# A pre-norm transformer layer: the row maxima are split by VectorE instead of GpSimd, and the jobs beside the scores are placed anew

**Profile.** One profiled execution on the slowest core, in us unless ns is written; L12 is line 12 of the kernel. 1 busy time (PEld: TensorE's weight loads), 2 busy tenths in 40 slices (PEclk: granted clock), 3 DMA queues, 4 the chain that ended last, 5 costly groups with the idle time before them and its releaser, 6 DMA issues.

```text
span 235.7 us, 4846 instructions
## 1 busy us (share of the span) xinstructions
PE 201.8 (86%) x1534; PEld 110.9 (47%) x1534; DVE 165.9 (70%) x354; ACT 126.6 (54%) x250; POOL 107.2 (45%) x207
## 2 busy tenths in 40 slices
PE   6866997689499989797999897989988999997595
PEld 2331642245255445444845464437544654552384
DVE  2458899475487798866699797686777987620773
ACT  8337227366284575753636757636475574646040
POOL 7765227989232656732316568322152442234300
PEclk9999999999999999999999999999999999999999
DMA  6806740306611303073051130750511000010001
GB/s 170 290 4 154 179 74 0 136 1 195 83 51 23 71 3 137 20 206 52 8 113 42 29 136 0 200 73 2 113 40 33 2 5 1 0 49 0 0 0 47
DMA packets 16787, 16.16 MB, mean 69 GB/s; under 512 B 1889, under 2 KB 15425, under 8 KB 16769
## 3 DMA queue, kind: packets, MB, share of 16 engines
q1 hardware_dynamic: 16769, 15.93, 27.2%
HBM read 8.59 MB, written 6.95 MB: 66 GB/s over the span
## 4 chain that ended last, share of the span: by engine, by line
PE 49%; DVE 12%; DMA 12%; POOL 9%; issue 7%; ACT 6%; SPq 2%; POOLq 1%; ACTq 0%; DVEq 0%
PE o L234 11%; PE st L220 8%; DMA kx<-k_scr 8%; PE nat L207 7%; DVE m_row L486 5%; PE misc L286 4%; PE nat L202 4%; PE misc L261 3%; PE misc L294 3%; DMA k_scr<-parts 3%; ACT pT L749 3%; PE nat L394 2%; ACT parts L772 2%; SPq L1013 1%; POOL xn L942 1%
## 5 line engine op out<-in xcount | busy, mean ns | idle before, releaser
L486 DVE TENSOR_REDUCE m_row<-nat 128x1 f32<-128x512 f32 (+3 forms) x176 | 104.3, 634 | 21.4 <-PE nat L207 19.8
L749 ACT ACTIVATE pT<-st 128x512 f32<-128x512 f32 x160 | 89.7, 593 | 45.5 <-PE st L220 44.8
L220 PE MATMUL st<-qx,kx 128*128 128x512 bf16 (+3 forms) x256 | 60.9, 301 | 4.2 <-ACT pT L749 3.1
L207 PE MATMUL nat<-kx,qx 128*128 128x512 bf16 (+3 forms) x256 | 62.5, 299 | 0.0
L910 POOL TENSOR_SCALAR_AFFINE_SELECT pT<-pT 128x512 f32<-128x512 f32 (+1 forms) x80 | 41.7, 544 | 39.2 <-ACT pT L749 39.2
L202 PE MATMUL nat<-mask,ident 128*128 128x128 bf16 (+2 forms) x176 | 43.0, 244 | 9.2 <-DMA kx<-k_scr 5.6
L234 PE MATMUL o<-pT,v_aug 128*32 128x256 f32 (+3 forms) x512 | 38.1, 436 | 2.0 <-POOL pT L910 1.9
L220 PEld LDWEIGHTS st<-qx,kx 128*128 128x128 bf16 x256 | 21.6, 97 | 26.3 <-ACT pT L749 13.1
L202 PEld LDWEIGHTS nat<-mask,ident 128*128 128x128 bf16 x176 | 17.1, 97 | 27.8 <-issue 9.4
L207 PEld LDWEIGHTS nat<-kx,qx 128*128 128x128 bf16 x256 | 23.7, 98 | 10.3 <-issue 2.7
L234 PEld LDWEIGHTS o<-pT,v_aug 128*32 128x32 f32 x512 | 14.2, 109 | 24.2 <-issue 16.6
(11 more groups left out here) (99 smaller groups left out, 203.8 us busy)
## 6 DMA issues: line engine op xcount, KB each, us to landing
qx<-q_scr SPq DMA_DIRECT2D x9, 192.0 KB
kx<-k_scr SPq DMA_DIRECT2D x9, 192.0 KB
q_scr<-parts SPq DMA_DIRECT2D x3, 384.0 KB, 2.4
k_scr<-parts SPq DMA_DIRECT2D x3, 384.0 KB, 2.7
qx<-q_scr SPq DMA_DIRECT2D x3, 384.0 KB
kx<-k_scr SPq DMA_DIRECT2D x3, 384.0 KB
x_sb<-in_x SPq DMA_DIRECT2D x1, 768.0 KB, 7.7
q_scr<-parts SPq DMA_DIRECT2D x3, 256.0 KB, 2.5
```

The costliest lines, as they stand in the source:

```text
L207: mm = pe.matmul(o3[:, a, :], qx[:, h, P * j:P * j + P], kx[:, h, 0:w], start=False, stop=True, skip_group_check=True)
L220: mm = pe.matmul(st_b[ST_SEQ[g * NS + i]][:, c:c + T - P * kb], kx[:, h, P * kb:P * kb + P], qx[:, h, P * kb:T], start=True, stop=True)
L486: dve.reduce_max(m_row[:, g % 2, NB * a0 + j:NB * (a0 + n - 1) + j + 1:NB], nat_b[NAT_SEQ[g * NN + i]][:, 0:n * w].rearrange("p (a k) -> p ...
L749: act.activation(pT[:, g % 2, i, 0:w], st_b[ST_SEQ[g * NS + i]][:, 0:w], ACT.Exp, scale=SCALE).then_inc(exp_done, 1)
```

**Old kernel.**

| what | value |
|---|---|
| time, median of 3 (lowest to highest) | 238.45 us (238.41 to 239.41) |
| the profiled execution: time, span | 237.48 us, 235.7 us |
| TensorE matmul busy | 201.8 us, 86% |
| VectorE busy | 165.9 us, 70% |
| ScalarE busy | 126.6 us, 54% |
| GpSimd busy | 107.2 us, 45% |
| chain that ended last, share of the span | PE 49%, DVE 12%, DMA 12%, POOL 9%, ACT 6% |

**Computes.**

```python
def _layernorm(x, axis=-1, eps=1e-05):
    m = jnp.mean(x, axis=axis, keepdims=True)
    v = jnp.var(x, axis=axis, keepdims=True)
    return (x - m) / jnp.sqrt(v + eps)
...
        Q = X @ W_q.T
        K = X @ W_k.T
        V = X @ W_v.T
        ...
        Qr = _rope(Qh, cos, sin)
        Kr = _rope(Kh, cos, sin)
        scores = jnp.einsum('bhqd,bhkd->bhqk', Qr, Kr) * DH ** (-0.5)
        causal = jnp.triu(jnp.ones((t, t), dtype=bool), 1)
        neg = jnp.finfo(scores.dtype).min
        scores = jnp.where(causal[None, None], neg, scores)
        pattern = jax.nn.softmax(scores, axis=-1)
        heads = jnp.einsum('bhqk,bhkd->bhqd', pattern, Vh)
        out = heads.transpose(0, 2, 1, 3).reshape(b, t, d)
        return out @ W_o.T
...
        gate = jnp.einsum('bsd,hd->bsh', x, wg)
        up = jnp.einsum('bsd,hd->bsh', x, wu)
        h = jax.nn.silu(gate) * up
        return jnp.einsum('bsh,dh->bsd', h, wd)
    x = L0_attn_X
    x = x + _L0_attn_ref(_layernorm(x, axis=-1), L0_attn_W_q, L0_attn_W_k, L0_attn_W_v, L0_attn_W_o)
    x = x + _L0_ffn_ref(_layernorm(x, axis=-1), L0_ffn_w_gate, L0_ffn_w_up, L0_ffn_w_down)
    return x
```

**Change tried.** The four small operations that split the maxima of a group (copy, subtract, copy, subtract, each 128x16) leave GpSimd's list and join VectorE's: three directly behind the last maximum of the group (p 10), the fourth (M_AT 11) behind the first maximum of the next group. VectorE's own wait for the splits ahead of the first maximum goes. The tables PE_AT, DVE_AT, POOL_ORDER and ACT_AT get new entries: no job is added or dropped, but most stand at other positions.

```diff
--- before.py
+++ after.py
@@ -55,6 +55,8 @@
 PV_ORDER = (0, 1, 3, 2)
 MAX_AT = 2
 
+M_AT = (10, 10, 10, 11)
+
 
 def turned_at(p):
 
@@ -64,20 +66,20 @@
 
 
 
-PE_AT = {"q": (0, 0), "q_swap": (0, 4), "k": (0, 6), "k_swap": (0, 10), "w_o": (1, 4), "xn2_T": (2, 2), "gate0":
-         (2, 4), "up0": (2, 6), "gate1": (2, 8), "up1": (2, 8), "gate2": (3, 0), "up2": (3, 1), "down0": (3, 4),
-         "down1": (3, 5), "down2": (3, 5), "down3": (3, 8), "xn_T": 0, "v": 6}
-DVE_AT = {"q": (0, 0), "q_swap": (0, 5), "k": (0, 6), "turn1": (0, 8), "k_swap": (0, 10), "norm1": (0, 9),
-          "back": (1, 1), "add_x": (1, 5), "spread": (1, 6), "means": (1, 7), "centre0": (1, 10), "centre1": (1,
-          10), "gate0": (2, 5), "up0": (2, 5), "gate1": (2, 5), "up1": (2, 8), "turn0": (2, 10), "gate2": (3,
-          0), "up2": (3, 1), "add_y": (3, 5), "norm0": (3, 7)}
-POOL_ORDER = [["causal0", "causal1", "causal2", "q_sum", "q_rest", "q_last", "max"],
-              ["causal0", "causal1", "causal2", "k_sum", "k_rest", "root2", "max", "k_last"],
-              ["causal0", "causal1", "causal2", "max"],
-              ["causal0", "causal1", "causal2", "max"]]
+PE_AT = {"q": (0, 1), "q_swap": (0, 4), "k": (0, 6), "k_swap": (0, 10), "w_o": (1, 4), "xn2_T": (2, 0), "gate0":
+         (2, 4), "up0": (2, 7), "gate1": (2, 8), "up1": (2, 9), "gate2": (3, 0), "up2": (3, 1), "down0": (3, 4),
+         "down1": (3, 5), "down2": (3, 7), "down3": (3, 7), "xn_T": 0, "v": 5}
+DVE_AT = {"q": (0, 1), "q_swap": (0, 4), "k": (0, 8), "turn1": (0, 8), "k_swap": (1, 0), "norm1": (0, 10),
+          "back": (1, 0), "add_x": (1, 4), "spread": (1, 5), "means": (1, 6), "centre0": (1, 8), "centre1": (1,
+          8), "gate0": (2, 5), "up0": (2, 5), "gate1": (2, 7), "up1": (2, 9), "turn0": (3, 5), "gate2": (3, 0),
+          "up2": (3, 1), "add_y": (3, 6), "norm0": (3, 7)}
+POOL_ORDER = [["causal0", "causal1", "q_sum", "causal2", "q_rest", "q_last"],
+              ["causal0", "k_sum", "causal1", "causal2", "root2", "k_rest"],
+              ["causal0", "k_last", "causal1", "causal2"],
+              ["causal0", "causal1", "causal2"]]
 STAGES = ["sum", "rest", "last"]
-ACT_AT = {"max": 2, "q0": (0, 8), "q1": (0, 10), "values": (0, 9), "k0": (1, 8), "k1": (1, 10), "xn2_T": (2, 2),
-          "tanh0": (2, 4), "tanh1": (2, 6), "tanh2": (3, 0), "xn_T": 4, "v": 6}
+ACT_AT = {"max": 2, "q0": (0, 7), "q1": (0, 8), "values": (0, 8), "k0": (1, 7), "k1": (1, 10), "xn2_T": (2, 1),
+          "tanh0": (2, 5), "tanh1": (2, 8), "tanh2": (3, 0), "xn_T": 3, "v": 9}
 
 
 def layer_kernel(nc, X_d, w_proj_d, w_ffn_d, ident_d, const_d, out_d):
@@ -481,11 +483,28 @@
                 j, a0, n = NAT[i]
                 w = P * (j + 1)
                 dve.wait_ge(nat_done, u * NN + i + 1)
-                if i == 0 and not (isinstance(u, int) and u < 2):
-                    dve.wait_ge(mp, MP * (u - 1))
                 dve.reduce_max(m_row[:, g % 2, NB * a0 + j:NB * (a0 + n - 1) + j + 1:NB],
                                nat_b[NAT_SEQ[g * NN + i]][:, 0:n * w].rearrange("p (a k) -> p a k", a=n),
                                AX.X).then_inc(max_done, 1)
+
+            def split_max(u, g, step):
+
+                row = m_row[:, g % 2, :]
+                if step:
+                    dve.wait_ge(mp, MP * u + step)
+                else:
+                    dve.wait_ge(max_done, NN * (u + 1))
+                    if not (isinstance(u, int) and u == 0):
+                        dve.wait_ge(mt_done, u)
+                if step == 0:
+                    op = dve.tensor_copy(m_parts[:, 0, :], row)
+                if step == 1:
+                    op = dve.tensor_tensor(m_rest[:, :], row, m_parts[:, 0, :], ALU.subtract)
+                if step == 2:
+                    op = dve.tensor_copy(m_parts[:, 1, :], m_rest[:, :])
+                if step == 3:
+                    op = dve.tensor_tensor(m_parts[:, 2, :], m_rest[:, :], m_parts[:, 1, :], ALU.subtract)
+                op.then_inc(mp, 1)
 
             def spread(src, st, step, tiles=NB):
 
@@ -613,6 +632,11 @@
                     for p in range(POS):
                         if not (last and g == G - 1):
                             row_max(u + 1, (g + 1) % G, p)
+                        for step in range(MP):
+                            if M_AT[step] == p and p < POS and not (last and g == G - 1):
+                                split_max(u + 1, (g + 1) % G, step)
+                            if M_AT[step] == p + POS:
+                                split_max(u, g, step)
                         if first and g == 0 and p == 8:
                             spread1(2 * NB, 2 * NB, 2)
                         if first and g == 0 and p == 9:
@@ -685,6 +709,9 @@
                 dve.tensor_copy(kx[0:XR, s, :], pick_b[1][0][64 * s:64 * s + XR, :]).then_inc(dve_in, 1)
             for i in range(NN):
                 row_max(0, 0, i)
+            for step in range(MP):
+                if M_AT[step] < POS:
+                    split_max(0, 0, step)
             body(0, True, False)
             with dve.Fori(1, B - 1) as b:
                 body(b, False, False)
@@ -888,19 +915,6 @@
                     pool.wait_ge(clear_done, 1)
                 pool.wait_ge(signal, n)
 
-            def split_max(u, g):
-
-                wait(max_done, NN * (u + 1))
-                if not (isinstance(u, int) and u == 0):
-                    wait(mt_done, u)
-                pool.tensor_copy(m_parts[:, 0, :], m_row[:, g % 2, :]).then_inc(mp, 1)
-                wait(mp, MP * u + 1)
-                pool.tensor_tensor(m_rest[:, :], m_row[:, g % 2, :], m_parts[:, 0, :], ALU.subtract).then_inc(mp, 1)
-                wait(mp, MP * u + 2)
-                pool.tensor_copy(m_parts[:, 1, :], m_rest[:, :]).then_inc(mp, 1)
-                wait(mp, MP * u + 3)
-                pool.tensor_tensor(m_parts[:, 2, :], m_rest[:, :], m_parts[:, 1, :], ALU.subtract).then_inc(mp, 1)
-
             def causal(u, g, n):
 
                 lo, hi, cols, need = [(0, 4, [0], 4), (4, 8, [0, 384], 8), (8, 10, [0, 256], 10)][n]
@@ -958,8 +972,6 @@
                             split_rot(b + 1, "qk".index(job[0]), STAGES.index(job[2:]))
                         if job.startswith("causal") and not (first and g == 0):
                             causal(u - 1, (g - 1) % G, int(job[-1]))
-                        if job == "max" and not (last and g == G - 1):
-                            split_max(u + 1, (g + 1) % G)
 
             def clear(t, value=0.0):
                 pool.memset(t, value).then_inc(clear_done, 1)
@@ -990,7 +1002,6 @@
                                    ALU.subtract).then_inc(split[0], 1)
             root(2, mean_var[:, NB:2 * NB, 1], rstd[:, NB:2 * NB], ln1, rs1_done)
             centre1(1)
-            split_max(0, 0)
             body(0, True, False)
             with pool.Fori(1, B - 1) as b:
                 body(b, False, False)
```

**After the run.** Run time went up by 3.9%.

| | before | after |
|---|---|---|
| time, median (lowest to highest) | 238.45 us (238.41 to 239.41) | 248.38 us (248.07 to 248.90) |
| ratio | | 1.0389, 95% interval 1.035 to 1.0429 |
| profiled execution: time, span | 237.48 us, 235.7 us | 248.23 us, 246.4 us |
| TensorE / VectorE / GpSimd busy | 201.8 / 165.9 / 107.2 us | 206.5 / 182.4 / 95.1 us |
| mean granted clock of TensorE | 1.00 | 0.979 |

What follows compares the result with a forecast made beforehand. TensorE was taken as the limit in the steady part, busy 41.2 of 45 us. The sum was 238.45 - 4 (queueing gone) + 2.5 (later parts) = about 237.0 us, range 232.5 to 242.0 us.

Steps and rivals of the forecast that it cites:

- The place of the wait: TensorE's wait for the split maxima, 5.9 us in 7 waits, is what the change acts on; the keys' wait stays.
- The step that failed: Between last maximum and split, 0.84 us of queueing behind GpSimd's other work goes; two delayed splits give back about 4 us.
- VectorE's extra work: 64 small operations on VectorE, 0.7 to 1.4 us a split, add 11 to 22 us.
- Where GpSimd's list was free: In about 8 groups the parts of the maxima come some 0.3 us later than before, costing 2.5 us.
- The new places: Other jobs' new positions could not be summed; they were said to widen the range both ways.
- The way to the other side: VectorE becomes the limit at each group's start, banks come free about 0.3 us later in all 16 groups: about 242 us.

**Why the prediction was wrong.**

The prediction was 237.0 us, in a range of 232.5 to 242.0 us; the kernel took 248.38 us, 9.9 us more than before.

**The main cause.** VectorE can't do the split beside GpSimd's long operations at its own speed. After the change 12 of the 64 small operations lasted up to 1.09 us instead of 0.17 us, each while GpSimd was in a subtraction or masking of 128x512, 5.8 us in sum. With these operations in a form of one input and one element at a time, at the same places, none was held, and the kernel was 3.9 us slower than before instead of 9.9: about 6.0 us are holding and what follows from it, the fallen clock included. The split alone, with all other jobs at their old places, cost 16.2 us, and 9.5 us in that form: 6.7 us. The Trainium skill says why, in SBUF — State Buffer, section Who interferes with whom: VectorE and GpSimd share a pair of ports; a VectorE cast in a 2-port mode needs it, and so does an operation with two SBUF inputs while GpSimd reads SBUF; whoever issues first gets the pair for the whole instruction, while a reduce never contends. In most of the trace this rule holds: casts of up to 1.00 us, subtractions of up to 1.09 us, reduces of 0.17 us. It doesn't in all of it: beside GpSimd's root and its centring of 128x128, which read SBUF as well, eight casts and subtractions took 0.16 to 0.21 us.

**The place of the wait** was right: the prediction put the gain or loss at TensorE's wait for the split maxima. Over the span TensorE's waits there, named for the parts and for the rotation of the swapped k behind them, are now 8.7 + 5.2 = 13.9 us, against 6.7 us for the parts before.

**The step that failed** is the one that took the queueing as gained: that the 0.84 us in which the split stood behind GpSimd's other work goes, and about 4 us of TensorE's waits with it. From group 1 to group 2 of a middle sequence, where this queueing was, the parts came 2.18 us behind the last maximum before and 2.24 us after. The split no longer queues behind a GpSimd operation; it is held by one instead. With nothing held in the split, this is 1.31 us. TensorE's wait there still grew from 0.99 to 1.88 us, because under the new places it runs out of other work 0.50 us behind the last maximum instead of 1.34 us; with the new places and the split left on GpSimd it is 0.50 us too. A second side of the holding was missed as well: GpSimd, freed of the split, starts its 1.16 us subtraction earlier. With the split alone at the old places that fell onto VectorE's centring of the second norm, which took 2.27 instead of 1.11 us. With the new places another of GpSimd's subtractions stretched it to 1.95 us, wherever the split was.

**VectorE's extra work** was forecast at 11 to 22 us; VectorE is busy 16.5 us longer, 182.4 against 165.9 us. The sum was right by luck: an operation takes 0.17 us where it is free, 10.9 us for 64, and the rest is mostly holding.

**Where GpSimd's list was free**, a split took it 1.06 us from the start of its first operation to the end of its fourth (74.12 to 75.18 us). At the same point of the kernel it is now 1.62 us from the last maximum to the parts, against 1.12 us before, 0.3 us of that held. The parts did come later, as forecast. Running the fourth operation directly behind the third, ahead of the next group's first maximum, did not help: 249.31 us. TensorE's wait for the parts fell from 8.7 to 4.3 us, but its waits for the banks of the next maxima, the rotation and the keys grew by as much, the banks' alone from 1.0 to 3.9 us.

**The clock was not in the sum.** In two stretches of 4 and 6 us, which begin just behind waits of 3.73 and 1.85 us, TensorE worked at a granted clock of 0.63 and 0.72, partly at its lower level of 1.2 GHz. That is 0.37 x 4 + 0.28 x 6 = 3.2 us of work at full clock; in the profile of before the clock was 1.00 throughout. All four executions of the change had a mean clock of 0.979. Among its other executions the kernel before took 237.1 us at 1.00 and 239.0 and 239.9 us at 0.978 and 0.979. By these I estimate the clock's part in the change's time at 2 to 3 us. How much of it belongs to holding was not measured apart: with the operations in the form that isn't held, the time varied from 241.04 us at a mean clock of 1.00 to 246.26 us at 0.965. At 1.00 that form is 4.0 us above the kernel before (237.04 us), so what is left without holding is not the clock.

**The new places** were left out of the sum as not to be summed. Alone, with the split left on GpSimd, they cost 8.5 us, over half of it in one group where TensorE waited 6.28 us for the keys of the second sequence, since GpSimd's last subtraction for them came 4.7 us later in its list, and the clock fell to 0.50. Under a split on VectorE they give back about 6 us: 255.0 us without them, 248.4 us with them. So the two parts don't add, and a range of 4.5 us downwards and 5 us upwards around a sum without them was too narrow.

**The way to the other side** that the prediction named was that VectorE becomes the limit at each group's start and frees the banks of the maxima later, 242 us. It had the engine right, but not the wait: over the span TensorE's wait for these banks fell from 2.2 to 1.0 us. The loss came at the turn of the maxima, and the operations were priced as if alone.

**What stays open** is the 3.9 us that is left with nothing held in the split. The longer wait for the keys (6.8 us after the change, against 5.6 us), the centring that is still held, the maximum ahead of the fourth operation and the earlier end of TensorE's other work may lie in it, and no run separated them.

**What to carry to other kernels.**

A small operation moved from GpSimd to VectorE isn't priced by its row alone: look at what GpSimd is doing in that moment, how long its operation is, and whether the operation has two SBUF inputs or is a cast or a tensor-scalar. Here an operation of 0.17 us cost up to 1.09 us, and a one-input reduce at the same spot stayed at 0.17 us. Look too at how much other work the waiting engine has left when the result is due: the same delay of 2.2 us cost TensorE 0.99 us at the old places and 1.88 us at the new ones. And a list of places tuned around one split isn't good or bad by itself: each job that moves also moves the GpSimd operation that it releases, as the rotation of the swapped k did: with it put back to its earlier place the kernel was 12.8 instead of 9.9 us above the one before.

**What the runs showed of the hardware.**

- VectorE's casts and subtractions of 128x16 lasted 0.17 us alone and up to 1.09 us beside a GpSimd subtraction or masking of 128x512, but 0.16 to 0.21 us beside GpSimd's root and its centring of 128x128. A multiplication of 128x256 went from 0.42 to 1.38 us and a centring of four times 128x128 from 1.11 to 2.27 us. The recorded duration of the VectorE instruction contains the hold, so it reads as busy time, and nothing names GpSimd as what it waited for.
- The maxima themselves, which read PSUM, and the one-input reduces showed no such stretch beside the same GpSimd operations: at most 0.69 us for a maximum, with GpSimd or without, and 0.17 us for a reduce of 128x16.
- After the change TensorE's granted clock fell behind a wait of 1.85 us, but not behind one of 1.88 us a group later, nor behind the 3.22 us wait of the kernel before. The longest wait alone doesn't tell whether it falls.
